# First projections on unsplit operands, bias matmuls of 128 rows, and a new instruction order

**Profiler page.** One profiled execution on the slowest core, in us unless ns is written; L12 is line 12 of the kernel. 1 busy time (PEld: TensorE's weight loads), 2 busy tenths in 40 slices (PEclk: granted clock), 3 DMA queues, 4 the chain that ended last, 5 costly groups with the idle time before them and its releaser, 6 DMA issues.

```text
span 255.1 us, 5609 instructions
## 1 busy us (share of the span) xinstructions
PE 226.2 (89%) x2144; PEld 199.9 (78%) x2144; DVE 162.2 (64%) x429; ACT 130.0 (51%) x304; POOL 97.0 (38%) x140
## 2 busy tenths in 40 slices
PE   0696494693989999999999999999999999999994
...
PEclk9999689568699999999999999999999999999999
...
DMA packets 5854, 11.11 MB, mean 44 GB/s; under 512 B 578, under 2 KB 3906, under 8 KB 5828
## 3 DMA queue, kind: packets, MB, share of 16 engines
...
...
## 4 chain that ended last, share of the span: by engine, by line
PE 77%; DVE 9%; issue 4%; ACT 4%; POOL 2%; DMA 2%; ACTq 0%; DVEq 0%; POOLq 0%
PE GG L791 26%; PE DM L791 19%; PE W L791 10%; DMA xs<-in_x 2%; DVE mx L655 2%; PE DM L798 2%; PE W L926 2%; PE W L913 2%; PE W L888 2%; PE W L871 2%; DVE xn_a L607 2%; PE GG L1090 2%; PE W L872 1%; PE W L915 1%; PE DM L1022 1%
## 5 line engine op out<-in xcount | busy, mean ns | idle before, releaser
L367 POOL TENSOR_TENSOR h_lo<-hf,h_hi 128x256 fp32r<-128x256 f32 x64 | 47.3, 746 | 76.9 <-ACT h_hi L391 53.0
L791 PE MATMUL GG<-jT_hi,wgu_hi 128*128 128x256 f32 x128 | 38.0, 297 | 0.7 <-DVE jT_lo L612 0.7
L791 PE MATMUL GG<-jT_lo,wgu_hi 128*128 128x256 f32 x128 | 36.1, 282 | 0.0
L791 PE MATMUL GG<-jT_hi,wgu_lo 128*128 128x256 f32 x128 | 36.1, 282 | 0.0
L791 PEld LDWEIGHTS GG<-jT_hi,wgu_hi 128*128 128x128 f32 x128 | 24.4, 190 | 2.1 <-DVE jT_lo L612 0.9
L519 ACT ACTIVATE hf<-GG 128x256 f32<-128x256 f32 x32 | 12.4, 386 | 26.2 <-PE GG L1090 21.0
L791 PEld LDWEIGHTS GG<-jT_lo,wgu_hi 128*128 128x128 f32 x128 | 24.4, 191 | 0.0
L791 PEld LDWEIGHTS GG<-jT_hi,wgu_lo 128*128 128x128 f32 x128 | 24.4, 191 | 0.0
L655 DVE TENSOR_REDUCE mx<-W 128x8 f32<-128x1024 f32 x14 | 17.1, 1223 | 6.3 <-PE W L888 5.8
L361 POOL TENSOR_TENSOR rms<-msq,neg_half 128x2 f32<-128x2 f32 x8 | 5.5, 694 | 40.3 <-DVE msq L625 40.3
L791 PE MATMUL GG<-jT_hi,w_hi 128*128 128x256 f32 x64 | 19.5, 305 | 0.3 <-DVE hf L699 0.3
...
## 6 DMA issues: line engine op xcount, KB each, us to landing
...
```

The source lines that it names most:

```text
L367: nc.gpsimd.tensor_tensor(h_lo[:, ring(k)], hf[:, ring(k)], h_hi[:, ring(k)].bitcast(f32), ALU.subtract).then_inc(S["lo_done"], 1)
L791: ins = MM(out, a, b, start=first and i == 0, stop=last and i == n - 1, skip_group_check=True)
```

**Starting point.**

- time, median of 3 runs: 256.2 us (255.7 to 256.6)
- the profiled execution: time, span: 257.26 us, 255.1 us
- TensorE matmul busy: 226.2 us (89%)
- VectorE, ScalarE, GpSimd busy: 162.2, 130.0, 97.0 us
- chain that ended last: PE 77%, DVE 9%, issue 4%, ACT 4%, POOL 2%, DMA 2%
- TensorE busy, tenths in 40 slices: `0696494693989999999999999999999999999994`
- granted TensorE clock, tenths: `9999689568699999999999999999999999999999`

**Task.**

```python
def _layernorm(x): return (x - mean(x)) / sqrt(var(x) + 1e-05)

# layer 0: cross attention with 16 heads of 16, softmax(q k_img^T / 4) v_img; then W_o
q     = rms_norm(linear(x, q_w, q_b), norm_q_w)
k_img = rms_norm(linear(ctx_img, k_img_w, k_img_b), norm_k_img_w)
v_img = linear(ctx_img, v_img_w, v_img_b)
...
x = x + tanh(g_xattn[0]) * L0_xattn(_layernorm(x), ctx_2048, ...)
x = x + tanh(g_ffn[0]) * L0_ffn(_layernorm(x), w_gate_up, w_down)    # silu(gate) * up, 1024 wide
x = x + tanh(g_xattn[1]) * L1_xattn(_layernorm(x), ctx_2048, mask)   # one head, masked, no weights
x = x + tanh(g_ffn[1]) * L1_ffn(_layernorm(x), Wr, br, W1, W2)       # gelu, 4 of 16 blocks by a router
```

**Change tried.** For the first pair (tiles 0 and 1) `kv`, `q` and the output projection `o` become plain f32 matmuls on the unsplit context, rows and weights. Their splits remain for later pairs and wait until the first pair has been read. `kv.0` stands ahead of `aT.0`. The bias matmul has 128 rows, with ones in the first two rows and zeros in the others. One f16 matmul (`warmup`) stands first on TensorE, and the constants are set up in another order. The lists of TensorE, VectorE, ScalarE and GpSimd are all new. Of the lists, only the beginnings are shown.

```diff
-        bias_row = sb("bias_row", [2, 2 * D], f32r)
+        bias_row = sb("bias_row", [P, 2 * D], f32r)
-        two = sb("two", [2, P], f32r)
+        two = sb("two", [P, P], f32r)
+        aT_raw = PTs[:, 0:PW]
+        oT_raw = sb("oT_raw", [P, D])
...
             "tensor": """
-                sprd aT.0 kv.0 q.0 q.1 wob kv.1 qkT.0 aT.1 s.0.0 s.0.1 mT.0 st.0.0 kv.2 q.2 st.0.1 qkT.1 aT.2 pv.0 s.1.0 qkT.2
-                s.1.1 oT.0 s.2.0 s.2.1 aoT.0 mT.1 mT.2 q.3 kv.3 st.1.0 o.0 st.1.1 st.2.0 pv.1 oT.1 qkT.3 aoT.1 st.2.1 s.3.0 o.1
-                s.3.1 pv.2 mT.3 oT.2 kv.4 aoT.2 q.4 fT.0 o.2 up.0.0 up.0.1 qkT.4 st.3.0 up.0.2 aT.3 s.4.0 st.3.1 up.0.3 s.4.1
+                warmup sprd kv.0 aT.0 wob q.0 q.1 kv.1 qkT.0 s.0.0 aT.1 s.0.1 qkT.1 mT.0 st.0.0 kv.2 q.2 st.0.1 s.1.0 s.1.1
+                pv.0 mT.1 oT.0 st.1.0 qkT.2 aoT.0 st.1.1 s.2.0 o.0 s.2.1 pv.1 mT.2 oT.1 kv.3 q.3 aoT.1 st.2.0 o.1 st.2.1 qkT.3
+                pv.2 s.3.0 fT.0 oT.2 s.3.1 up.0.0 up.0.1 aT.2 mT.3 up.0.2 kv.4 aoT.2 up.0.3 q.4 o.2 up.0.4 up.0.5 st.3.0 qkT.4
...
             def setup():
+                nc.gpsimd.memset(two[:].bitcast(f32), 0.0).then_inc(S["consts"], 1)
...
+                nc.gpsimd.memset(two[0:2, :].bitcast(f32), 1.0).then_inc(S["ident_ready"], 1)
+                nc.gpsimd.memset(bias_row[:].bitcast(f32), 0.0).then_inc(S["bias_zero"], 1)
...
             def c_split(t):
-                pool.wait_ge(S["c_hi_done"], t + 1)
+                pool.wait_ge(S["c_hi_done"], t)
...
             def a_high(t):
                 act.wait_ge(S["a_T"], t + 1)
-                late(act, "q_done", 2 * t)
-                copy(aT_hi[:], M, "a_hi")
+                if t == 0:
+                    copy(aT_raw, M, "a_raw")
+                else:
+                    if t > 1:
+                        act.wait_ge(S["q_done"], 2 * t)
+                    copy(aT_hi[:], M, "a_hi")
...
             def wkv_lo():
+                    dve.wait_ge(S["kv_done"], 2)
...
             def wq_lo():
                 dve.wait_ge(S["wq_hi"], 1)
+                dve.wait_ge(S["q_done"], 2)
...
+            def warm_ready():
+                pe.wait_ge(S["patterns_ready"], 1)
+                keep_warm(1, 0)
...
             def kv(i):
                 t, j, A = i // 2, i % 2, abank(i)
-                pe.wait_ge(S["c_split"], t + 1)
                 if i == 0:
+                    pe.wait_ge(S["ctxT0_in"], 16)
+                    pe.wait_ge(S["wkv_in"], 16)
+                    pe.wait_ge(S["bias_ready"], 1)
+                if i >= 2:
+                    pe.wait_ge(S["c_split"], t)
+                    pe.wait_ge(S["mT_done"], i if i > 2 else 1)
+                if i == 2:
                     pe.wait_ge(S["wkv_lo"], 2)
+                MM(A[:, 0:D], two[:], bias_row[:, 0:D], start=True, stop=False, skip_group_check=True)
+                if t == 0:
+                    for kc in range(KC):
+                        ins = MM(A[:, 0:512], csT[:, j * D + kc * P:j * D + (kc + 1) * P], wa_raw[:, NQ + kc * 2 * D:NQ + (kc + 1) * 2 * D],
+                                 start=False, stop=kc == KC - 1, skip_group_check=True)
+                else:
+                    ins = split_mm(A[:, 0:512], [(cols(c_hi, c_lo, j * D + kc * P, P), cols(wa_hi, wa_lo, NQ + kc * 2 * D, 2 * D))
+                                                 for kc in range(KC)], first=False)
+                ins.then_inc(S["kv_done"], 1)
...
             def out_proj(i):
+                if i < 2:
+                    pe.wait_ge(S["o_raw"], i + 1)
...
+                        ins = MM(dbank(i)[:, 512:512 + D], oT_raw[:, kc * P:(kc + 1) * P], wa_raw[:, w], start=kc == 0, stop=kc == KC - 1,
+                                 skip_group_check=True)
```

More of the change, by code:

```diff
@@ L36, in build @@
     M_ORDER = """
-        aT.0 aT.1 aT.2 d.1 fT.0 aT.3 fT.1 fT.2 lT.0 lsc.0 lpT.0 lro.0 lT.1 fT.3 rT.0 rrt.0 rlT.0 lsc.1 rpT.0 lpT.1
-        lro.1 lT.2 lsc.2 rT.1 rrt.1 rlT.1 lpT.2 rpT.1 lT.3 lsc.3 lro.2 lpT.3 lro.3 rT.2 rrt.2 rlT.2 rpT.2 rT.3 rrt.3
-        rlT.3 rpT.3""".split()
+        aT.0 aT.1 d.1 fT.0 aT.2 aT.3 fT.1 lT.0 fT.2 lsc.0 lpT.0 lro.0 lT.1 fT.3 rT.0 rrt.0 rlT.0 rpT.0 lsc.1 lT.2 lpT.1
+        lsc.2 lro.1 lpT.2 rT.1 rrt.1 rlT.1 lT.3 rpT.1 lsc.3 lro.2 lpT.3 lro.3 rT.2 rrt.2 rlT.2 rpT.2 rT.3 rrt.3 rlT.3
+        rpT.3""".split()
     M_DONE = {"aT": ("a_lo", 1), "fT": ("j_lo", 1), "lT": ("lT_done", 1), "lsc": ("l_sel", 1), "lpT": ("plT_done", 1),
@@ L154, in build @@
             wkv_hi wkv_lo wq_hi wq_lo wo_hi wo_lo pool_hi act_hi pool_lo vec_lo
-            a_stats a_var a_vare a_rstd a_xn a_T a_hi a_lo c_hi_done c_split gob_added
+            a_stats a_var a_vare a_rstd a_xn a_T a_raw a_hi a_lo c_hi_done c_split gob_added
             kv_done q_done k_ss q_ss v_done msq_done rms_done qn_done k16_hi q16_hi q16_lo k16_lo
             qkT_done QT_done KT_done s_done max_done nm_hi nm_done mT_ps mT_done st_done PT_done pv_done po_done
-            oTok_done rden_done attn_done oT_ps oT_hi_done oT_lo_done o_done x1_done
+            oTok_done rden_done attn_done oT_ps o_raw oT_hi_done oT_lo_done o_done x1_done
             f_stats f_var f_vare f_rstd f_xn f_T j_hi j_lo up_done th_done uu_done hf_done g_done hi_done lo_done dn_part x2_done
@@ L161, in build @@
             b_stats b_var b_vare b_rstd b_xn b_T rt_ps lg_done lgT_ps t8_done lgv_done rep_done mr_done pen_done penT_ps penT_done
-            x4_done wn_step spread_ready spread_out""".split()}
+            x4_done wn_step bias_zero spread_ready spread_out""".split()}
         LOAD, PIECE = 1024, 512
@@ L178, in build @@
             "tensor": """
-                sprd aT.0 kv.0 q.0 q.1 wob kv.1 qkT.0 aT.1 s.0.0 s.0.1 mT.0 st.0.0 kv.2 q.2 st.0.1 qkT.1 aT.2 pv.0 s.1.0 qkT.2
-                s.1.1 oT.0 s.2.0 s.2.1 aoT.0 mT.1 mT.2 q.3 kv.3 st.1.0 o.0 st.1.1 st.2.0 pv.1 oT.1 qkT.3 aoT.1 st.2.1 s.3.0 o.1
-                s.3.1 pv.2 mT.3 oT.2 kv.4 aoT.2 q.4 fT.0 o.2 up.0.0 up.0.1 qkT.4 st.3.0 up.0.2 aT.3 s.4.0 st.3.1 up.0.3 s.4.1
-                pv.3 dn.0.0 dn.0.1 mT.4 oT.3 q.5 aoT.3 kv.5 o.3 up.0.4 st.4.0 up.0.5 dn.0.2 st.4.1 qkT.5 dn.0.3 pv.4 s.5.0
@@ L183, in build @@
[L183 to L194, removed]
-            "vector": """
[L196 to L206, removed]
@@ L207, in build @@
-            "scalar": """
[L208 to L221, removed]
@@ L222, in build @@
-            "gpsimd": """
[L223 to L228, removed]
+                warmup sprd kv.0 aT.0 wob q.0 q.1 kv.1 qkT.0 s.0.0 aT.1 s.0.1 qkT.1 mT.0 st.0.0 kv.2 q.2 st.0.1 s.1.0 s.1.1
@@ new lines, in build @@
+                pv.0 mT.1 oT.0 st.1.0 qkT.2 aoT.0 st.1.1 s.2.0 o.0 s.2.1 pv.1 mT.2 oT.1 kv.3 q.3 aoT.1 st.2.0 o.1 st.2.1 qkT.3
+                pv.2 s.3.0 fT.0 oT.2 s.3.1 up.0.0 up.0.1 aT.2 mT.3 up.0.2 kv.4 aoT.2 up.0.3 q.4 o.2 up.0.4 up.0.5 st.3.0 qkT.4
+                up.0.6 s.4.0 st.3.1 up.0.7 s.4.1 pv.3 dn.0.0 mT.4 oT.3 q.5 aoT.3 kv.5 o.3 aT.3 st.4.0 dn.0.1 dn.0.2 st.4.1
+                dn.0.3 dn.0.4 fT.1 pv.4 qkT.5 up.1.0 oT.4 s.5.0 up.1.1 up.1.2 s.5.1 dn.0.5 aoT.4 dn.0.6 dn.0.7 mT.5 o.4 q.6
@@ new lines, in build @@
+                st.5.0 kv.6 st.5.1 up.1.3 up.1.4 pv.5 qkT.6 dn.1.0 dn.1.1 oT.5 s.6.0 up.1.5 aoT.5 up.1.6 s.6.1 o.5 up.1.7 mT.6
+                dn.1.2 st.6.0 kv.7 lT.0 st.6.1 q.7 fT.2 dn.1.3 pv.6 lsc.0 up.2.0 up.2.1 oT.6 qkT.7 up.2.2 lpT.0 s.7.0 dn.1.4
+                aoT.6 dn.1.5 s.7.1 up.2.3 o.6 mT.7 lro.0 st.7.0 dn.1.6 dn.1.7 st.7.1 up.2.4 pv.7 dn.2.0 dn.2.1 oT.7 up.2.5
+                aoT.7 dn.2.2 lT.1 o.7 up.2.6 up.2.7 dn.2.3 dn.2.4 fT.3 dn.2.5 dn.2.6 rT.0 up.3.0 up.3.1 rrt.0 up.3.2 rlT.0
@@ new lines, in build @@
+                up.3.3 dn.2.7 rpT.0 up.3.4 lsc.1 up.3.5 dn.3.0 dn.3.1 lT.2 up.3.6 lpT.1 up.3.7 dn.3.2 dn.3.3 dn.3.4 lsc.2
+                bup.0.0 lro.1 dn.3.5 dn.3.6 dn.3.7 lpT.2 bup.0.1 bup.0.2 rT.1 bdn.0.0 bup.0.3 bup.0.4 rrt.1 bup.0.5 rlT.1
+                bdn.0.1 bdn.0.2 lT.3 bup.0.6 bup.0.7 rpT.1 bdn.0.3 lsc.3 bup.1.0 bup.1.1 lro.2 bdn.0.4 bdn.0.5 lpT.3 bdn.0.6
+                bdn.0.7 bup.1.2 bup.1.3 lro.3 bdn.1.0 bdn.1.1 bdn.1.2 bup.1.4 rT.2 bdn.1.3 bup.1.5 bup.1.6 rrt.2 bup.1.7 rlT.2
@@ new lines, in build @@
+                bdn.1.4 bdn.1.5 bdn.1.6 rpT.2 bdn.1.7 bup.2.0 bup.2.1 rT.3 bup.2.2 bup.2.3 bdn.2.0 bup.2.4 rrt.3 bup.2.5 rlT.3
+                bup.2.6 bdn.2.1 bdn.2.2 bdn.2.3 bdn.2.4 rpT.3 bup.2.7 bup.3.0 bdn.2.5 bup.3.1 bdn.2.6 bdn.2.7 bup.3.2 bup.3.3
+                bdn.3.0 bup.3.4 bup.3.5 bdn.3.1 bdn.3.2 bup.3.6 bup.3.7 bdn.3.3 bdn.3.4 bdn.3.5 bdn.3.6 bdn.3.7""",
+            "vector": """
+                bl aln.0 axn.0 const const2 msq.0 aln.1 qn.0 kl.0 ql.0 msq.1 wkvl qn.1 KT.0 axn.1 ql.1 mx.0.0 kl.1 mx.0.1 al.1
+                wql KT.1 wl.0 aln.2 wl.1 msq.2 mx.1.0 qn.2 mx.1.1 ql.2 kl.2 at.0 KT.2 wl.2 mx.2.0 mx.2.1 x1.0 axn.2 aln.3 at.1
+                wl.3 msq.3 wl.4 qn.3 x1.1 kl.3 ql.3 fln.0 KT.3 fxn.0 mx.3.0 fl.0 mx.3.1 at.2 u.0.0 al.2 u.0.1 u.0.2 valid ol.2
```

(113 more changed lines are left out.)

31 lines of the change are left out of this document (12 added, 19 removed).

**Forecast.** TensorE was taken as the bound: saturated from 80 us on, before that idle for 25 us in a chain hopping between engines. 2 + 1.5 + 2.7, about 6 us off 256.2, gave 250.0 us, range 245.5 to 254.5.

**After the run.** Run time went down by 4.4%.

The kernel takes 245.2 us (median of 4 runs, 244.6 to 245.7) against 256.4 us for the kernel before on the same chip: a ratio of 0.9564, 95% interval 0.9533 to 0.9596, or 11.2 us less.

A forecast was written before the change was run, and what follows sets the result against it.

The forecast's parts named there:

- earlier start: At the kernel's start: first-pair products skip the wait for splits, first context product precedes row transposes; 2 us earlier.
- earlier feed-forward chunks: Before 80 us, where TensorE idles 25 us: the new order's earlier chunks save 1 to 2 us idle, summed as 1.5.
- the bias: Where TensorE is saturated: 128 rows remove gaps after some eight to ten bias matmuls, about 0.3 us each; 2.4 to 3 us.
- The price of plain f32: In first-pair projections and output projections: plain f32 products cost some 1.5 us more than three split passes, mostly hidden.
- The way to a slower kernel: Before 80 us: longer TensorE idling keeps its clock low, using up the saving; about 258 us, chance of slower 0.12.

**Why the prediction was right in direction and too small.**

The forecast was 250.0 us, 6 us faster, as a sum of 2 us for an earlier start, 1.5 us for less idle time through earlier feed-forward chunks in the new order, and 2.7 us for the bias. Measured were 245.2 us, 11.2 us faster. Two terms of the sum failed: the new order, which was priced without TensorE's clock, brought 4.0 us, and the bias brought 4.2 us.

**The main cause.** No single part carries the gain. It is the sum of three that were measured one on top of the other: the bias matmuls of 128 rows, alone in the kernel before, brought 256.55 us down to 252.4 us (4.2 us); the new order on top of them, with the first pair still split, brought 248.4 us (4.0 us); and the unsplit first pair on top of both 245.2 us (3.2 us). One trace of each shows what kind of time each part took away (for the new order it is the fastest run; its other three had a mean clock of 0.966 to 0.972):

| kernel | span | TensorE busy | not busy | mean clock |
|---|---|---|---|---|
| before | 255.1 us | 226.2 us | 28.9 us | 0.953 |
| with bias matmuls of 128 rows | 250.2 us | 221.1 us | 29.1 us | 0.949 |
| and the new order | 245.5 us | 216.2 us | 29.3 us | 0.986 |
| and the unsplit first pair | 243.1 us | 217.9 us | 25.2 us | 0.986 |

The bias and the order shortened TensorE's busy time; only the unsplit first pair shortened its idle time. The parts support each other: taken out one at a time, the changed kernel took 253.6 us with the old order, 253.1 us with a bias of 2 rows and 248.4 us with a split first pair, so that order and bias are each needed for most of the gain.

**The new order: priced as idle time, with the clock left out.** This step failed. The forecast expected 1.5 us less idle time from earlier feed-forward chunks, and had TensorE's clock only as a danger that could make the kernel slower; in the sum it stood at nothing. With the new order the first feed-forward matmul did come earlier, at 59.3 us instead of 72.9 us, but TensorE's idle time stayed at 29 us. What fell was its busy time, by 4.9 us, while the mean clock rose from 0.949 to 0.986. From the kernel before to the changed one the time at half clock fell from 24.0 us to 6.8 us. That the clock matters by itself was shown by putting 38 matmuls without use into TensorE's waits of the kernel before: 3.1 us faster, at a clock of 0.984 to 0.986. With bias matmuls of 128 rows the same filling brought 252.4 us down to 248.7 us, and the new order with a split first pair 248.4 us. So the clock is a large part of what the new order gave, about half by the ratios to the kernel before and nearly all by the medians; the intervals are too wide to settle it.

**The bias, mis-sized.** The other step that failed was to price the bias only where TensorE is saturated, at 2.7 us. The mechanism is as forecast: the matmul behind a bias of 2 rows started 0.31 us later, behind one of 128 rows 0.12 us later. But the eight bias matmuls of the first two pairs stand in the early chain too, some of them at half clock. The first query product started 0.51 us after its 2-row bias (at 15.57 us) and 0.21 us after one of 128 rows (at 14.75 us). With the wide bias alone about 3.0 us were won between the first bias matmul and 71 us, which the sum did not have, and 1.9 us behind it, less than the 2.7 us of the sum.

**The earlier start, about right in size.** Forecast were 2 us. In the new order the unsplit first pair brought 3.2 us by the medians; in traces of the same clock the first feed-forward matmul and the last matmul both came 2.0 to 2.1 us sooner than with the split. The start did depend on the order, which the forecast had not said: put into the old order, the same unsplit pair brought nothing (253.6 us against 252.4 us without it). The splitting that it puts off landed there on a full VectorE, 2.36 us for two subtractions at 26.55 us; the next pair waited 0.67 us for them and began no sooner than with the pair split.

**The price of plain f32.** It was forecast as some 1.5 us more TensorE work, mostly hidden, and the traces bear this out: at the same clock TensorE was busy for 1.7 us more than with the split pair, and the kernel was faster all the same. The first context product took 3.18 us unsplit and 2.86 us split, at half clock but for the end of the unsplit one, in time that TensorE had waited before.

**The way to a slower kernel** (longer idle time and a lower clock before 80 us) did not come about. With the old lists and the same operands the mean clock did stay low, 0.950 to 0.959, but the time was 253.6 us, still less than before.

What stays open: why the clock fell in the changed kernel with a bias of 2 rows. All eight of its runs had a lower mean clock than the changed kernel, but in the old order the wide bias did not raise the clock. The changed moments of the waits could explain that as well as the bias matmuls themselves, and no run tells the two apart. Nor was the warm-up matmul taken out alone; it counts here as part of the new order.
